# Relative-position stage by pairs of heads, with the first head's maxima inside it

## What was changed

The relative-position stage takes two heads at a time, with two buffers for the queries, the high results and the low results. A bank holds four pieces of 96 columns; rows and columns results lie at partitions 0 to 47 and 64 to 111, and one store moves 112 partitions (the 16 between are unused), so that the arrays in memory have 128 rows for each head. Queries and keys lie in arrays of their own with C rows. The table and the first pair's queries are loaded in the stage before. The first head's keys, queries, values and first block of low parts are loaded inside the stage, and its 42 chunks of maxima run on four other banks: 30 between the fills, from the third pair on, and 12 behind the last fill. The one-hot keys of both buffers and the identity are made once. The stage is unrolled instead of a loop. The buffers of the projection stage lie in the memory of later ones.

```diff
+RH = 2
+UP = 64
+TABW = UP + REL + UP - SIDE + 1
 def phase_qkv(...)
+            def load_q0(blk, par):
+                sp.wait_ge(q_out[par], Q_STORES * (blk // 2) + 2 * Q_STORES)
+                cols = slice(blk * TB, (blk + 1) * TB)
+                for n, src in enumerate((q_hi_d, q_hi_d, q_lo_d)):
+                    sp.dma_start(q0[n * HD:(n + 1) * HD, :, cols].bitcast(F32),
+                                 src[0:RH * HD, cols].rearrange("(h d) n -> d h n", d=HD)).then_inc(q0_in, 16)
+
+            for blk in range(BLOCKS):
+                par = blk % 2
+                store_q(blk, par)
+                store_k(blk, par)
+                if blk == 0:
+                    sp.wait_ge(ident_ok, 3)
+                if blk == BLOCKS - 1:
+                    load_q0(blk, par)
+                store_v(blk, par)
+                if blk < BLOCKS - 1:
+                    load_q0(blk, par)
...
 def phase_rel(...)
-        CPB = 2
-        BANKS = 8
-        FILLS = 2 * SIDE // CPB
-        GROUPS = HEADS // HPT
-        Q_PARTS = 4
+        CPB = TB // (RH * SIDE)
+        BANKS = 4
+        HALF = SIDE // CPB
+        FILLS = 2 * HALF
+        GROUPS = HEADS // RH
+        ALL = FILLS * GROUPS
         ORDER = (1, 0)
+        ROWS = (slice(0, UP), slice(UP, UP + SIDE))
+        BOTH = UP + SIDE
+        CHUNKS = UNITS - SHIFT
+        FIRST_FILL = 2 * FILLS
+        BEHIND = 12
...
-        q_sb = sb("q_sb", [K3, HPT, S], F32R)
-        out_hi = [room[0:SIDE, :, :].bitcast(F32R), sb("out_hi", [SIDE, HPT, S], F32R)[:]]
-        out_lo = [sb(f"out_lo{a}", [SIDE, HPT, S], F32R)[:] for a in range(2)]
+        q_sb = [q0, sb("q_sb1", [K3, RH, S], F32R)]
+        out_hi = [room[:, 2 * i:2 * i + 2, :].bitcast(F32R) for i in range(2)]
+        out_lo = [sb(f"out_lo{i}", [P, RH, S], F32R) for i in range(2)]
...
+            def store(g):
+                sp.wait_ge(r_hi, FILLS * (g + 1))
+                sp.wait_ge(r_lo, FILLS * (g + 1))
+                for o, d in ((out_hi, rel_hi_d), (out_lo, rel_lo_d)):
+                    sp.dma_start(d[g * RH:(g + 1) * RH, 0:BOTH, :].rearrange("h r n -> r h n"),
+                                 o[g % 2][0:BOTH, :, :].bitcast(F32)).then_inc(r_out[g % 2], 16)
...
+            load_q(1)
+            for g in range(GROUPS):
+                if g + 2 < GROUPS:
+                    sp.wait_ge(ps_ok, FILLS * (g + 1))
+                    load_q(g + 2)
+                store(g)
+                if g == 0:
+                    sp.wait_ge(hot_ok, HOT_STEPS // 2 - 1)
+                    load_keys(sp, 0, keys[0], k_hi_d, hi_in)
+                    sp.wait_ge(hot_ok, HOT_STEPS)
+                    load_rest_keys(sp, 0, keys[1], k_hi_d, k_lo_d, val, v_d, rest_in)
+                    sp.wait_ge(r_out[0], 32)
+                    load_query(sp, 0, query_hi, q_hi_d, rel_hi_d, hi_in)
+                    load_query_rest(sp, 0, 0, query_rest, q_hi_d, q_lo_d, rel_lo_d, rest_in)
+                if g == GROUPS - 1:
+                    store_max(0)
+                    store_max(1)
+                    sp.wait_ge(m_out, 32)
+                    sp.dma_start(query_rest[TOP - 1:TOP, :, :].bitcast(F32),
+                                 m_d[0:1, 0:QB].rearrange("r (a n) -> r a n", a=1).broadcast_to([1, VARIANTS, QB])).then_inc(rest_in, 16)
...
         @block.tensor
+            for n in range(ALL):
+                g, f = n // FILLS, n % FILLS
+                a, bank = ORDER[f // HALF], n % BANKS
+                if f == 0 and g:
+                    pe.wait_ge(q_in[g % 2], 48 * ((g + 1) // 2))
+                if n >= BANKS:
+                    pe.wait_ge(r_lo, n - BANKS + 1)
...
+                for k in range(CPB):
+                    c = f % HALF * CPB + k
+                    if a == 0:
+                        out = ps[0:UP, bank, 0:TB].rearrange("r (c h y) -> r c h y", h=RH, c=CPB)[:, k, :, :]
+                        last = pe.matmul(out, tab[:, 0, UP + SIDE - 1 - c:2 * UP + SIDE - 1 - c], q_sb[g % 2][:, :, c:S:SIDE],
+                                         start=True, stop=True)
+                    else:
+                        out = ps[0:BOTH, bank, 0:TB].rearrange("r (h c x) -> r h c x", h=RH, c=CPB)[:, :, k, :]
+                        last = pe.matmul(out, tab[:, 1, SIDE - 1 - c:UP + REL - c], q_sb[g % 2][:, :, c * SIDE:(c + 1) * SIDE],
+                                         start=True, stop=True)
+                last.then_inc(ps_ok, 1)
+                for s in chunk_after.get(n, ()):
+                    chunk(s)
+            for s in range(CHUNKS - BEHIND, CHUNKS):
+                chunk(s)
...
+            for n in range(ALL):
+                g = n // FILLS
+                if n % FILLS == 0 and g >= 2:
+                    dve.wait_ge(r_out[g % 2], 32 * (g // 2))
+                dve.wait_ge(r_hi, n + 1)
+                dve.tensor_tensor(places(out_lo, n), results(n), places(out_hi, n).bitcast(F32), ALU.subtract).then_inc(r_lo, 1)
+                for s in chunk_after.get(n, ()):
+                    chunk(s)
+            for s in range(CHUNKS - BEHIND, CHUNKS):
+                chunk(s)
...
 def phase_attention(...)
-            load_hi(0, 0)
-            load_kv(0, 0)
-            for b in range(QBLOCKS):
-                load_rest(0, b)
-            for b in range(2):
-                load_max(0, b)
-
-            sp.wait_ge(hot_ok, HOT_STEPS)
+            sp.sem_inc(hi_in[0], HI_LOADS)
+            sp.sem_inc(kv_in[0], 48)
+            sp.sem_inc(rest_in[0], REST_LOADS)
+            sp.sem_inc(negt_ok, 2)
+            sp.sem_inc(m_out, 16)
+            for b in range(1, QBLOCKS):
+                load_query_rest(sp, 0, b, query_rest[b], q_hi_d, q_lo_d, rel_lo_d, rest_in[b])
+            load_max(0, 1)
             start(0, 0)
...
-            for s in range(UNITS - SHIFT):
-                reduce_both(s, [ps_m, ps_s[:, 0:2, :], ps_s[:, 2:4, :]][s % 3])
```

More of the change, by code:

```diff
@@ L31 @@
 VW = 2 * HD + 1
+RH = 2
+UP = 64
+TABW = UP + REL + UP - SIDE + 1
+Q_STORES = 16 * 2
+K3 = 3 * HD
 SCALE = float(HD) ** -0.5
@@ L46, in sem, with part @@
             return ctx.enter_context(nc.semaphore(name))
-        x_sb = sb("x_sb", [P, TILES, C])
-        xn = [sb(f"xn{i}", [P, TPB, C]) for i in range(2)]
+        WIDE = KC * 3 * C
+        def part(v, at, *dims):
+            size = dims[0] * dims[1]
+            return v[:, at:at + size].rearrange("p (a b) -> p a b", a=dims[0])
+        room_flat = room[:].rearrange("p h n -> p (h n)")
+        keys_flat = keys[:].rearrange("p h n -> p (h n)")
+        rest_flat = query_rest[:].rearrange("p v n -> p (v n)")
+        x_sb = part(room_flat, 0, TILES, C)
+        xn = [part(room_flat, TILES * C + i * TPB * C, TPB, C) for i in range(2)]
         stats = [sb(f"stats{i}", [P, TPB, 6]) for i in range(2)]
@@ L92, in phase_qkv @@
         st_out = [sem(f"st_out{i}") for i in range(2)]
+        q_out = [sem(f"q_out{i}") for i in range(2)]
+        q0_in = sem("q0_in")
         block = ctx.enter_context(nc.Block())
         x_v = x.rearrange("(t p) c -> p t c", p=P)
-        qk_hi_v = qk_hi_d.rearrange("(m p) n -> p m n", p=P)
-        qk_lo_v = qk_lo_d.rearrange("(m p) n -> p m n", p=P)
+        q_hi_v, q_lo_v, k_hi_v, k_lo_v = (v.rearrange("(m p) n -> p m n", p=P) for v in (q_hi_d, q_lo_d, k_hi_d, k_lo_d))
         v_dv = v_d.rearrange("h p n -> p h n")
@@ L108, in _ @@
             sp.dma_start(b_v[:], qkv_b[2 * C:3 * C].rearrange("(a n) -> a n", a=1).broadcast_to([P, C])).then_inc(bv_in, 16)
[L110 to L124, removed]
+            for r in range(3):
+                sp.dma_start(tab_raw[r * HD:(r + 1) * HD, :, UP:UP + REL], rel_t.rearrange("a d n -> d a n")).then_inc(tab_in, 16)
@@ new lines, in store_q, with store_k @@
+            def store_q(blk, par):
+                sp.wait_ge(hi_ok, OPB * blk + KC)
+                sp.wait_ge(lo_ok, OPB * blk + KC)
+                for v, d in ((qk_hi, q_hi_v), (qk_lo, q_lo_v)):
+                    sp.dma_start(d[:, :, blk * TB:(blk + 1) * TB], v[par][:, 0:KC, :].bitcast(F32)).then_inc(q_out[par], 16)
+            def store_k(blk, par):
+                sp.wait_ge(hi_ok, OPB * blk + QK_TILES)
+                sp.wait_ge(lo_ok, OPB * blk + QK_TILES)
+                for v, d in ((qk_hi, k_hi_v), (qk_lo, k_lo_v)):
+                    sp.dma_start(d[:, :, blk * TB:(blk + 1) * TB], v[par][:, KC:QK_TILES, :].bitcast(F32)).then_inc(st_out[par], 16)
@@ L327 @@
 LEAD = 3
+REST_LOADS = 16 * 5
+HI_LOADS = 16 * 4
 LOW_LEAD = 2
@@ L409, in phase_rel @@
         r_lo = sem("r_lo")
-        r_out = [sem(f"r_out{a}") for a in range(2)]
+        r_out = [sem(f"r_out{i}") for i in range(2)]
+        hi_in = sem("hi_in2")
+        rest_in = sem("rest_in2")
+        mm_ok = sem("mm_ok2")
+        mx_ok = sem("mx_ok2")
+        neg_ok = sem("neg_ok2")
+        turned = sem("turned4")
+        negt_ok = sem("negt_ok2")
+        m_out = sem("m_out2")
         block = ctx.enter_context(nc.Block())
@@ L425, in group @@
```

(118 more changed lines are left out.)

211 lines of the change are left out of this document (96 added, 115 removed).

## The program it belongs to

```python
qkv = x @ qkv_w + qkv_b            # x: layer norm of (1, 48, 48, 384)
attn = jnp.einsum('bqd,bkd->bqk', q * scale, k)      # 12 heads of 32, 2304 x 2304
Rh = _rel_gather(rel_pos_h, H); Rw = _rel_gather(rel_pos_w, W)   # (48, 48, 32)
rel_h = jnp.einsum('bhwc,hkc->bhwk', qr, Rh)
rel_w = jnp.einsum('bhwc,wkc->bhwk', qr, Rw)
bias = (rel_h[..., :, None] + rel_w[..., None, :]).reshape(B * nh, S, S)
attn = jax.nn.softmax(attn + bias, axis=-1)
out = jnp.einsum('bqk,bkd->bqd', attn, v)
```

## The kernel as it stood

| | us |
|---|---|
| Median of 3 runs | 2330.17 |
| The profiled execution | 2332.33 |
| Its span in the profile | 2330.6 |
| TensorE busy in the span | 2061.9 (88%) |
| VectorE busy | 1783.8 (77%) |
| ScalarE busy | 1661.2 (71%) |
| GpSimd busy | 756.0 (32%) |
| Relative-position stage's queries begin to arrive | about 128 |
| The first head's attention in steady work | about 373 |

### One profiled run, no edit

One profiled execution on the slowest core, in us unless ns is written; L12 is line 12 of the kernel. 1 busy time (PEld: TensorE's weight loads), 2 busy tenths in 40 slices (PEclk: granted clock), 3 DMA queues, 4 the chain that ended last, 5 costly groups with the idle time before them and its releaser, 6 DMA issues. The chain is left out here.

```text
span 2330.6 us, 38125 instructions
## 1 busy us (share of the span) xinstructions
PE 2061.9 (88%) x12356; PEld 1882.0 (81%) x12356; DVE 1783.8 (77%) x3335; ACT 1661.2 (71%) x2909; POOL 756.0 (32%) x523
## 2 busy tenths in 40 slices
PE   6933347999999999999999999965799999999997
PEld 6922226888888888888888888744799999999997
DVE  5654446999999999999999998556677777777774
ACT  3344405888888888888888888912577778877785
POOL 0030031445444554445454445530122211221121
PEclk9955577999999999999999999977799999999999
DMA  6778893465544655546555454132566766777774
GB/s 208 223 164 188 189 168 72 85 127 101 105 95 77 125 106 101 103 76 116 107 101 113 78 106 79 57 122 93 170 212 215 223 216 215 220 219 226 214 211 115
DMA packets 123366, 334.59 MB, mean 144 GB/s; under 512 B 17648, under 2 KB 56008, under 8 KB 117860
## 3 DMA queue, kind: packets, MB, share of 16 engines
q1 hardware_dynamic: 111888, 312.42, 54.2%
q0 software_dynamic: 10400, 19.87, 3.9%
q10 hardware_dynamic: 960, 0.80, 0.1%
HBM read 269.62 MB, written 63.43 MB: 143 GB/s over the span
## 5 line engine op out<-in xcount | busy, mean ns | idle before, releaser
L891 DVE TENSOR_REDUCE mx<-ps_m 128x1 f32<-128x384 f32 x1212 | 643.4, 553 | 102.4 <-PE ps_m L746 96.8
L842 ACT ACTIVATE p_hi<-ps_s 128x768 fp32r<-128x768 f32 x648 | 528.2, 815 | 138.8 <-PE ps_s L760 135.3
L595 POOL TENSOR_TENSOR p_lo<-p_f,p_hi 128x768 fp32r<-128x768 f32 x216 | 398.8, 1846 | 614.9 <-ACT p_f L848 614.9
L848 ACT ACTIVATE p_f<-ps_s 128x768 f32<-128x768 f32 x648 | 525.1, 810 | 1.3 <-POOL p_lo L595 1.3
L746 PE MATMUL ps_m<-key_hi,query_hi 128*128 128x384 f32 x1240 | 418.2, 344 | 49.6 <-DMA query_hi<-rel_hi_d 40.2
L595 DVE TENSOR_TENSOR p_lo<-p_f,p_hi 128x768 fp32r<-128x768 f32 x432 | 417.0, 965 | 38.8 <-ACT p_f L848 37.9
L1580 ACT CAST w_hi<-w_raw 128x384 fp32r<-128x384 f32 x600 | 290.2, 516 | 135.8 <-PE ps_o L1557 130.3
L1698 DVE TENSOR_TENSOR w_lo<-w_raw,w_hi 128x384 fp32r<-128x384 f32 x600 | 316.5, 556 | 79.0 <-ACT w_hi L1580 78.9
L757 PE MATMUL ps_s<-query_hi,key_hi 128*128 128x384 f32 x1296 | 338.7, 342 | 12.5 <-DMA query_rest<-m_d 10.4
L770 PE MATMUL ps_o<-p_hi,val 128*65 128x384 f32 x1296 | 331.7, 337 | 1.8 <-POOL p_lo L595 1.6
L760 PE MATMUL ps_s<-query_rest,key_rest 121*128 121x384 f32 x1296 | 332.2, 338 | 0.0
(11 more groups left out here) (209 smaller groups left out, 2927.8 us busy)
## 6 DMA issues: line engine op xcount, KB each, us to landing
w_raw<-w_u SPq DMA_DIRECT2D x200, 576.0 KB, 4.6
query_rest<-rel_lo_d SPq DMA_DIRECT2D x36, 864.0 KB
query_rest<-qk_lo_d SPq DMA_DIRECT2D x36, 576.0 KB
query_rest<-qk_hi_d SPq DMA_DIRECT2D x36, 576.0 KB
rel_lo_d<-out_lo SPq DMA_DIRECT2D x6, 1728.0 KB, 30.6
query_hi<-rel_hi_d SPq DMA_DIRECT2D x12, 864.0 KB, 18.5
v_d<-v_sb SPq DMA_DIRECT2D x6, 1170.0 KB, 7.5
val<-v_d SPq DMA_DIRECT2D x12, 585.0 KB, 7.3
```

Source lines behind the costliest of these rows:

```text
L595: engine.tensor_tensor(p_lo[r][:], p_f[idx % 2], p_hi[r][:].bitcast(F32), ALU.subtract).then_inc(lo_done(0, idx)[0], 1)
L842: act.activation(p_hi[r][:], ps_s[:, bank:bank + 2, 0:TB], ACT.Exp).then_inc(hi_ok, 1)
L848: act.activation(p_f[idx % 2], ps_s[:, bank:bank + 2, 0:TB], ACT.Exp).then_inc(f_ok, 1)
L891: dve.tensor_reduce(mx[s // TILES][:, s // 3 % 6, col:col + 1], ps_m[:, c, 0:TB], AX.X, ALU.max).then_inc(mx_ok, 1)
```

## On the chip

New time over old: 0.9694, so faster.

The changed kernel takes 2259.46 us (median of 4 runs, 2257.3 to 2259.72), the kernel before 2330.03 us beside it: a ratio of 0.9694 (95% interval 0.9677 to 0.971), 70.6 us less. The profiled spans are 2257.5 and 2330.6 us: the profiled execution of the kernel before was some 2 us above its median, so that the profiles differ by 73.1 us and the medians by 70.6.

What follows compares the result with a forecast made beforehand. Transfers were taken to bound the relative-position stage: steady attention at 300 us instead of 373 (73 us less), 7 us given back, about 2 us for constants saved, so -68 us and 2262 us, range 2230 to 2300.

Steps and rivals of the forecast that it cites:

- Transfers set the pace of the stage: Relative-position stage: DMA engines 0.86 busy from 128 to 290 us, VectorE only 86.65 us, so transfers are the limit.
- The bytes, 38.6 MB, and a full queue of 220 GB/s, so that the stage's transfers end at 293 us: Relative-position stage: stores, queries and first head's operands total 38.6 MB, taking 175 us from 118 us at 220 GB/s.
- The loads and the maxima in the stage are what saves time: Relative-position stage: operand loads (26 us), 30 of 42 chunks of maxima and the maxima's first trip run under the stores.
- The first pair's queries loaded early save 10 us: Stage before: loading the first pair's queries there removes some 10 of the 21 us from 107 to 128 us.
- The second and third blocks' operands hold up the second head's first maxima, 7 us given back: Start of attention: 4.3 MB queued ahead of the second head's load delay its first maxima, costing 7 us.
- About 2 us for constants: Constants, place not stated: about 2 us saved, taking the sum from -66 to -68 us.
- The other side, fills of 1.7 us: Relative-position stage: four short matmuls per bank make 144 fills 1.7 us each, stage ends at 375 us; slower, chance 0.03.

## Afterwards

### Why the prediction was right, and which steps in it were wrong

The total was right, 2262 us foretold and 2259.46 measured, inside the range of 2230 to 2300. That it came so close is in part luck. At the first scores of attention, where the sum had 73 us, the changed kernel was 87.1 us ahead, 14 more; attention then gave 16.3 us back where the sum had 7, which is 9 more. The two errors nearly cancelled.

**The main cause of the outcome.** No net gain is left without two parts of the change: the stores that read more partitions, and the first head's loads and maxima inside the stage. With both undone the kernel took 2329.76 us, a ratio of 1.0002 to the kernel before. With only the overlap undone it was 2280.12 us (2.1% below the kernel before, so 49 us from the stores' side and what goes with it); with only the spread of the stores undone, 2287.07 us (42 us below). Both together give 70.6 us, 20 less than the sum of 49 and 42; each is worth less once the other is there.

The time of attention's first scores shows the steps, one profile for each kernel. It was 366.17 us before the change and 345.72 with both parts undone (20.5 us earlier, about half of it by the first queries, which are loaded in the stage before). With the stores spread it was 305.84 (39.9 us more), with the first head's loads inside the stage too 297.32 (8.5 more), and with 30 of the 42 chunks of maxima between the fills 279.08 (18.2 more). Taken in this order the stores are the largest step. The first step doesn't show in the whole time of the kernel with both parts undone, since attention took 20.4 us longer there.

**Why the stores are faster.** While the last stores of the stage drained, the DMA engines were fully busy in every kernel, but moved 195 GB/s before the change, 358 GB/s after it, 233 GB/s with each store cut into one of partitions 64 to 111 and one of 0 to 47, and 196 GB/s with both of these read from partitions 0 to 47. The last two differ in nothing but the partitions that are read; the kernel took 2265.15 and 2287.07 us with them. Changing the layout in memory alone left the kernel before at 2330.71 us, and issuing its stores by pairs of heads alone at 2326.88 us. It is therefore the partitions that the transfers in flight read; cutting a store by heads and its layout in memory are not the cause. The Trainium skill, page "SBUF — State Buffer", section "Door 1: The DMA port swizzle", says that partitions 0 to 63 reach only the eight even ones of 16 ports and 64 to 127 the others, four partitions and the four 32 above them sharing one port, at 27.2 GB/s a port. By that page, as an estimate, 48 partitions from 0 are limited by ports that carry 8 of them, 48 / 8 x 27.2 = 163 GB/s, and 112 by the same, 112 / 8 x 27.2 = 381 GB/s. The traces agree with the order of the two, not with the first as a limit: 195 GB/s is a fifth above its estimate, and 358 is 6% below the other. The same page, section "Can I just issue two DMAs to hit both halves?", says that two transfers at once, on partitions 0 and 64, gain only 6% over a single one. The traces show more here, and they decide: the two halves in turn gave 233 against 196 GB/s, 19% more, and with each wide store cut in two like this the kernel took only 7 us longer.

**Step by step.**

- *Transfers set the pace of the stage.* Right before the change. After it, half right: from 145 to 205 us the queue was full, and TensorE waited 18.3 us for the first head's queries; from 208 to 262 us TensorE was busy without a gap and VectorE for 52.39 of 54 us, while the DMA share was 0.78. Which of the two engines held the other up there was not tried. The sum never priced TensorE. In the stage it has 119.11 us of work at the half clock, more than VectorE's 111.72 us (127 had been reckoned): the fills rose from 60.2 us to about 93 with four short matmuls a fill in place of two longer ones, and the maxima add 40.4 (group by group; the groups overlap a little).
- *The bytes, 38.6 MB, and a full queue of 220 GB/s, so that the stage's transfers end at 293 us.* The bytes were right (259 GB/s over 149 us is 38.6 MB). The rate failed: 259 GB/s at a share of 0.87 is 298 GB/s of a full queue, as the stores went at 358 and not at 195 GB/s. The last stores were through at about 275 us, and attention was in steady work from 284 us instead of 300. The 38.6 MB need 130 us of such a queue and not 175.
- *The loads and the maxima in the stage are what saves time.* The mechanism works but was given too much. The 26 us of loads and 30 of 42 chunks (28.5 us of VectorE) had been counted as covered; the time with the overlap undone shows 23 us for the lot. At the first scores the loads were worth 8.5 us and the chunks 18.2. Moving only the 30 chunks behind the fills cost 13 to 16 us, and the last stores started 9 us earlier without them, since inside the stage they take time of TensorE and VectorE from the fills. It was not more than 9, for the fills then waited for transfers: ScalarE 43.6 us for stores instead of 16.0.
- *The first pair's queries loaded early save 10 us.* Right at the first scores, which came 10.5 us later with the queries loaded late. The kernel as a whole was 17 to 19 us slower; 5.7 us of that lie in attention, where 17 of 33 blocks were long instead of 12 (below). Why was not found.
- *The second and third blocks' operands hold up the second head's first maxima, 7 us given back.* Mechanism and size are right as far as they go: TensorE waits 9.2 us at 305 us, and up to the first store of a row of maxima attention took 7.3 us more than before. With the second head's load issued first, the kernel took 2249.04 us, 7 to 10 us less. But only 3.7 us of it had come by the end of the second block, as another wait of 4.8 us took the place of the 9.2. And attention gave back 16.3 us in all: the 9.0 us in its later blocks had no term in the sum.
- *About 2 us for constants.* Not shown. The stages behind attention took 2.3 us less, but the other profiles scatter as much: 806.0 to 808.3 us in the three with the old stages, 804.0 to 806.9 in the eight with the new.
- *The other side, fills of 1.7 us.* It did not come: a fill of four short matmuls takes TensorE 0.79 us (28.3 us for 144 matmuls of 112 weight columns) or 0.50 us (18.0 for 144 of 64); one of two longer matmuls took 0.42 us before (60.2 us for 288).

**What stays open.** Attention works in blocks, and a row of maxima is stored once in each. From one such store to the next it took 31.4 to 32.2 us in every block before the change; with the changed stages some blocks take 32.7 to 32.9 us, with the same instructions. One profile of each kernel:

| Kernel | Attention, us | Up to the first such store | Long ones of the 33 blocks behind |
|---|---|---|---|
| Before | 1156.1 | 34.8 | 0 |
| Changed | 1172.5 | 42.2 | 12 |
| Second head's load first | 1163.8 | 31.3 | 4, and one of 39.9 us |
| First pair's queries late | 1178.2 | 43.9 | 17 |
| Overlap undone | 1168.9 | 43.5 | 5 |
| Overlap and spread of the stores undone | 1176.5 | 42.3 | 17 |

So 9.0 of the 16.3 us come from long blocks, and a difference of some 5 us between two variants can come from their number alone: of the 8.7 us that attention saved with the second head's load first, 5.0 lie there. The subtraction for the low parts takes 989 ns on VectorE and 1887 ns on GpSimd in the changed kernel, instead of 966 and 1846. What moves them (the places of the buffers, or which engine's instruction meets which) was not tried, nor whether two executions of one kernel have the same number of long blocks. A load spread over more partitions was not tried either.

### What to carry to other kernels

When the DMA engines show a full share, look at the GB/s beside it and at the partitions that the transfers read or write: 195 GB/s at a share of 0.98 was a queue held up by its source, and moving half of the rows to partitions from 64 on gave 358. Price every engine for a stretch into which work is moved, at the clock that it has there, since one that had time to spare (TensorE and VectorE here) may be the next to bind. And when a stage starts with loads for later work, put those needed first at the head of the queue, and look for the wait behind the one that goes: here one reordering took a wait of 9.2 us away and left one of 4.8.

### What the runs showed of the hardware that was not expected

- TensorE was busy for 54.00 of 54 us, from 208 to 262 us, with matmuls of 96 and 384 columns, and the granted clock stayed at 0.50 (1.2 GHz) throughout. It rose with attention, 1.00 (2.4 GHz) from 284 to 300 us. A busy TensorE alone did not bring the full clock, and the short matmuls are not the whole reason. With all 42 chunks of maxima behind the fills, TensorE did the matmuls of 384 columns alone (and one short transpose) from 260 to 290 us, busy for 27.28 of 30 us, and the clock stayed at 0.50; in the kernel before, the same chunks from 316 to 358 us, with TensorE busy for 28.60 of 42 us, had a mean of 0.83. What raises it was not found. First the changed kernel's attention, then the chunks:

```profile
284.00:300.00 16.00, 16.00 (x93) 14.52 (x93) 14.05 (x24) 14.62 (x20) 5.54 (x3) 1.00 1.04 172
```

```profile
260.00:270.00 10.00, 9.07 (x20) 4.97 (x20) 8.83 (x11) 0.00 (x0) 0.00 (x0) 0.50 0.56 206
270.00:280.00 10.00, 9.11 (x22) 4.84 (x22) 9.05 (x11) 0.26 (x1) 0.00 (x0) 0.50 0.00 0
280.00:290.00 10.00, 9.10 (x20) 4.84 (x20) 9.07 (x10) 0.00 (x0) 0.00 (x0) 0.50 0.00 0
```

- Two stores in turn from the two halves of the partitions moved 233 GB/s at a busy share of 0.95, between 196 (both from one half) and 358 (one store over both).
